# Weight conversion in 192 paced pieces, keys and values of a head pair in one row, and extra filler work at the end of a row of units

## The edit

The conversion of an expert is cut from two large transfers into 24 (128 rows of `w1` or `w2` each), 192 in all, each of them held back until a given step of attention has been reached; they are spread evenly from the first step of row 1 to the first step of unit 60 of 64. Their innermost run is 512 elements. The biases are copied at the end in two transfers. Keys and values of a head pair and a group of 512 tokens lie side by side in one HBM tensor and one buffer, and a unit has one load in place of two. The fillers are dealt out with 13.5 units of weight (a projection of eight matmuls weighs 27) more at step `LAG` of each unit, just ahead of its first values matmuls, and correspondingly less elsewhere.

```diff
-CONVERT = ((), (0,), (1,), (2,), (3, 4), (5,), (6, 7))
-    k_hbm = dscr("k_hbm", [8, 128, N], BF16)
-    v_hbm = dscr("v_hbm", [8, 128, NT, 2 * VP], BF16)
+    kv_hbm = dscr("kv_hbm", [8, 128, NG, KVC], BF16)      # KVC = 512 + 8 * VP
-    k_buf = where.put("k_buf", [128, 2, N], BF16)
-    v_buf = where.put("v_buf", [128, 2, NT, 2 * VP], BF16)
+    kv_buf = where.put("kv_buf", [128, 2, NG, KVC], BF16)
...
-        per_unit = sum(weight(item) for item in todo) / (share * (n1 - n0 - (8 if qc else 0)))
-        here = n0
+        edge = {unit0[8 * qc + f] + LAG: 13.5 for f in range(8)}
+        total = sum(weight(item) for item in todo)
+        per_unit = (total - 13.5 * 8 * share) / (share * (n1 - n0 - (8 if qc else 0)))
+        here, room_left = n0, per_unit
         for item in todo:
-            here = max(here, first.get(item, n0))
+            if here < first.get(item, n0):
+                here, room_left = first[item], per_unit + edge.get(first[item], 0)
             for i in range(8):
-                n = min(int(here), n1 - 1)
+                while room_left <= 0 and here < n1 - 1:
+                    here += 1
+                    room_left += per_unit + edge.get(here, 0)
+                n = here
                 put(pe_at, n, k, i)
-                here += weight(item) / 8 / per_unit
+                room_left -= weight(item) / 8
...
-        e.dma_start(k_buf[:, par, 0:(qc + 1) * 512], k_hbm[fc, :, 0:(qc + 1) * 512]).then_inc(s_kv[par], 16)
-        e.dma_start(v_buf[:, par, 0:4 * (qc + 1), :], v_hbm[fc, :, 0:4 * (qc + 1), :]).then_inc(s_kv[par], 16)
+        e.dma_start(kv_buf[:, par, 0:qc + 1, :], kv_hbm[fc, :, 0:qc + 1, :]).then_inc(s_kv[par], 16)
...
-        for qc in range(NG):
-            e.wait_ge(s_xb, 16 * (qc + 1))
-            ...
-                for ex in CONVERT[qc]:
-                    convert(e, ex)
+        add_bias(e, 0)
+        qc = 1
+        for i in range(NE * 24):
+            n = CONVERT_FROM + i * (CONVERT_TO - CONVERT_FROM) // (NE * 24)   # unit0[8], unit0[60]
+            if n >= unit0[8 * qc + 8] - 8:
+                add_bias(e, qc)
+                qc += 1
+            e.wait_ge(s_s, 2 * n)
+            convert(e, i // 24, i % 24)
...
-        e.dma_start(w1_hbm[sl, 0:4 * HFF].bitcast(BF16).rearrange("p (c h) -> p c h", h=HFF),
-                    w1[ex].rearrange("(c p) h -> p c h", p=128)).then_inc(s_cv, 16)
-        (the same for w2, and the two biases)
+        if i < 8:
+            to, rows_in = w1_hbm[sl, i * HFF // 2:(i + 1) * HFF // 2], w1[ex, i * 128:(i + 1) * 128, :]
+        else:
+            i -= 8
+            to, rows_in = w2_hbm[sl, i * DM // 2:(i + 1) * DM // 2], w2[ex, i * 128:(i + 1) * 128, :]
+        e.dma_start(to.bitcast(BF16).rearrange("p (s h) -> p s h", h=512),
+                    rows_in.rearrange("p (s h) -> p s h", h=512)).then_inc(s_cv, 16)
```

More of the change, by code:

```diff
@@ L22 @@
 RING = 10
+KVC = 512 + 8 * VP
 NKS = 3
@@ L387, in landed @@
         return 16 * n
-    NCV = 4 * NE
+    NCV = 24 * NE + 2
+    CONVERT_FROM, CONVERT_TO = unit0[8], unit0[60]
     def sync_prog(e):
@@ L402, in sync_prog @@
         e.wait_ge(s_ones, 1)
[L403 to L406, removed]
+        e.dma_start(kv_hbm[:, :, 0, :].rearrange("f p c -> p f c"), kv_buf[:, 0]).then_inc(s_kv0st, 16)
         load_x(e, 3)
@@ L428, in transfer @@
             e.wait_ge(s_fc, fill_no["k", c, f] + 1)
-            e.dma_start(k_hbm[f, :, c * 512:(c + 1) * 512], k_stage[:, m % NKS, :]).then_inc(s_kst[m % NKS], 16)
+            e.dma_start(kv_hbm[f, :, c, 0:512], k_stage[:, m % NKS, :]).then_inc(s_kst[m % NKS], 16)
         elif what == "v":
             e.wait_ge(s_fc, fill_no["v", 4 * a + 3, 1] + 1)
-            e.dma_start(v_hbm[:, :, 4 * a:4 * a + 4, :].rearrange("f p t c -> p f (t c)"),
+            e.dma_start(kv_hbm[:, :, a, 512:KVC].rearrange("f p c -> p f c"),
                         v_stage[:].rearrange("p f t c -> p f (t c)")).then_inc(s_vst, 16)
@@ L459, in load_kv @@
         if fc == 0:
-            e.wait_ge(s_kv0st, 32)
+            e.wait_ge(s_kv0st, 16)
             for i in range(NKS):
@@ L492, in gpsimd_prog @@
         e.wait_ge(s_cst, 112)
-        for qc in range(NG):
-            e.wait_ge(s_xb, 16 * (qc + 1))
-            for qt in range(4):
-                e.tensor_tensor(x2_sb[:, qt, :], x2_sb[:, qt, :], bo_sb[:], ALU.add).then_inc(s_xbo, 1)
-            if qc < NG - 1:
-                for ex in CONVERT[qc]:
-                    convert(e, ex)
+        add_bias(e, 0)
[7 more added lines that the diff above has]
+            convert(e, i // 24, i % 24)
+        for qc in range(qc, NG):
+            add_bias(e, qc)
+        for table, at, bias in ((w1_hbm, 4 * HFF, b1_l), (w2_hbm, 8 * DM, b2_b)):
+            e.dma_start(table.rearrange("(e p) c -> p e c", p=128)[:, :, at:], bias.rearrange("e p c -> p e c")
+                        ).then_inc(s_cv, 16)
         last_row, last_token = e.to_reg(NE * 128 - 1), e.to_reg(N - 1)
@@ L537, in gpsimd_prog, with convert, add_bias @@
                                  bounds_check=last_token, oob_is_err=False).then_inc(s_out[t % NROW], 16)
-    def convert(e, ex):
+    def convert(e, ex, i):
         sl = slice(ex * 128, (ex + 1) * 128)
-        e.dma_start(w1_hbm[sl, 0:4 * HFF].bitcast(BF16).rearrange("p (c h) -> p c h", h=HFF),
-                    w1[ex].rearrange("(c p) h -> p c h", p=128)).then_inc(s_cv, 16)
[L544 to L547, removed]
+        if i < 8:
[5 more added lines that the diff above has]
+                    rows_in.rearrange("p (s h) -> p s h", h=512)).then_inc(s_cv, 16)
+    def add_bias(e, qc):
+        e.wait_ge(s_xb, 16 * (qc + 1))
+        for qt in range(4):
+            e.tensor_tensor(x2_sb[:, qt, :], x2_sb[:, qt, :], bo_sb[:], ALU.add).then_inc(s_xbo, 1)
     def fetch_rows(e, t):
@@ L619, in scores @@
             qc, fc, par = u // 8, u % 8, side(u)
-            at = fc * 512 + kb * 128 if u < 8 else kb * 128
+            chunk, at = fc if u < 8 else kb // 4, kb % 4 * 128
             if n == unit0[u]:
@@ L623, in scores @@
                 if u >= 8:
-                    e.wait_ge(s_kv[par], 32 * kv_loads(u))
+                    e.wait_ge(s_kv[par], 16 * kv_loads(u))
             if n >= 2:
@@ L628, in scores @@
                 hs = slice(h2 * 64, h2 * 64 + 64)
-                e.matmul(PS01[:, n % 2, h2, d * 128:512], k_buf[hs, par, at:at + 128],
+                e.matmul(PS01[:, n % 2, h2, d * 128:512], kv_buf[hs, par, chunk, at:at + 128],
                          q_buf[hs, qc % 2, fc, d * 128:512], start=True, stop=True).then_inc(s_s, 1)
@@ L633, in weighted @@
             u, kb, d = units[n]
-            at = 4 * u + kb if u < 8 else kb
+            chunk, at = u if u < 8 else kb // 4, 512 + kb % 4 * 2 * VP
             e.wait_ge(s_exp, n + 1)
@@ L640, in weighted @@
             for h2 in range(2):
-                v = v_buf[:, side(u), at, h2 * VP:h2 * VP + 65]
+                v = kv_buf[:, side(u), chunk, at + h2 * VP:at + h2 * VP + 65]
                 for qt in range(d, 4):
@@ L724, in vector_prog @@
         own = Steps(e, s_dve)
+        first_values = kv_buf[:, 0, :, 512:KVC].rearrange("p f (t c) -> p f t c", t=4)
         def stat1(p):
@@ L758, in take @@
                 c = a // 4
-                to = v_stage[:] if c else v_buf[:, 0].rearrange("p (f t) c -> p f t c", f=8)
+                to = v_stage[:] if c else first_values
                 if c >= 2:
@@ L765, in take @@
                 if a == 0:
-                    to = k_buf[:, 0, j * 512:(j + 1) * 512]
+                    to = kv_buf[:, 0, j, 0:512]
                 else:
@@ L830, in vector_prog @@
         for b in range(2):
-            e.memset(v_buf[:, 0, :, b * VP + 64:(b + 1) * VP], 1.0)
+            e.memset(first_values[:, :, :, b * VP + 64:(b + 1) * VP], 1.0)
             i = e.memset(v_stage[:, :, :, b * VP + 64:(b + 1) * VP], 1.0)
```

## The program it belongs to

```python
x = x + attn(layernorm(x), Wq, Wkv, Wo, bo)      # 16 heads of 64, causal softmax, then @ Wo + bo
x = x + moe(layernorm(x), Wr, br, W1, b1, W2, b2)
# moe: p = softmax(tokens @ Wr + br); e = argmax(p); gate = p[e]      (8 experts)
#      gate * (relu(tokens @ W1[e] + b1[e]) @ W2[e] + b2[e])          W1[e] 1024x2048, W2[e] 2048x1024
```

## Baseline

| | value |
|---|---|
| time, median of 3 | 2499.91 us (2478.02 to 2571.76) |
| the profiled execution: its time | 2452.74 us |
| its span (slowest core) | 2451.0 us |
| PE busy | 1922.5 us (78%) |
| ACT busy | 1236.3 us (50%) |
| DVE busy | 684.0 us (28%) |
| POOL busy | 311.7 us (13%) |
| chain that ended last | PE 47%, DMA 21%, ACT 16%, DVE 7%, issue 7% |
| of it: v_buf<-v_hbm, k_hbm<-k_stage | 12%, 6% |
| values matmuls (L644), first and last start | 113.8 and 1756.1 us |

### Profiler output for the unedited kernel

The page is one execution under the profiler, slowest core; times in us unless marked ns, Lnnn a source line. Parts: engine busy times, 40 slices in busy tenths (PEclk is TensorE's granted clock), DMA queues, the critical chain, the costliest instruction groups (busy, mean ns, idle before and its releaser), DMA issues.

```text
span 2451.0 us, 54152 instructions; the slowest of 8 cores (2381.2 to 2451.0 us)
## 1 busy us (share of the span) xinstructions
PE 1922.5 (78%) x20458; PEld 1154.1 (47%) x20610; DVE 684.0 (28%) x1399; ACT 1236.3 (50%) x1842; POOL 311.7 (13%) x295
## 2 busy tenths in 40 slices
PE   1787458568868857895988698888749999999997
PEld 0344224334434423452445344554436667767775
DVE  2355225224323321331233111120252222222222
ACT  0033226337647735784888688989602222222222
POOL 2000200200200200010001000010013333333321
PEclk9899779889979968997999899998969999999999
DMA  9322883882892699949615999241336555565540
GB/s 202 88 79 79 148 138 116 150 141 88 179 169 92 151 144 167 176 139 139 158 74 148 140 163 169 90 157 71 130 120 233 189 184 192 194 233 188 183 154 23
DMA packets 111943, 354.10 MB, mean 144 GB/s; under 512 B 18768, under 2 KB 35536, under 8 KB 102224
## 3 DMA queue, kind: packets, MB, share of 16 engines
q0 software_dynamic: 59824, 190.51, 38.0%
q1 hardware_dynamic: 51584, 151.20, 20.7%
q10 hardware_dynamic: 288, 8.92, 0.9%
HBM read 661.49 MB, written 134.55 MB: 325 GB/s over the span
## 4 chain that ended last, share of the span: by engine, by line
PE 47%; DMA 21%; ACT 16%; DVE 7%; issue 7%; ACTq 0%; DVEq 0%; another core or an unknown queue 0%; SPq 0%; POOLq 0%
ACT pT_sb L1029 16%; DMA v_buf<-v_hbm 12%; PE PS L703 12%; PE PO L718 11%; DMA k_hbm<-k_stage 6%; PE PS L629 6%; PE PO L644 5%; DMA x_g<-x_in 2%; PE PB L595 2%; PE PA L590 2%; PE PB L590 2%; PE PA L595 1%; PE PB L599 1%; DVE bn_sb L730 1%; PE PA L593 1%
## 5 line engine op out<-in xcount | busy, mean ns | idle before, releaser
L1029 ACT ACTIVATE pT_sb<-PS 128x1024 bf16<-128x1024 f32 (+3 forms) x1152 | 1047.1, 966 | 607.3 <-PE PS L629 587.5
L629 PE MATMUL PS<-q_buf,k_buf 64*128 64x512 bf16 (+3 forms) x2304 | 452.2, 386 | 233.8 <-DMA v_buf<-v_hbm 193.5
L644 PEld LDWEIGHTS PO<-v_buf,pT_sb 128*128 128x128 bf16 x8448 | 404.6, 100 | 317.1 <-issue 179.3
L644 PE MATMUL PO<-v_buf,pT_sb 128*128 128x65 bf16 x8448 | 467.6, 197 | 94.9 <-DVE attn_tm L826 65.9
L629 PEld LDWEIGHTS PS<-q_buf,k_buf 64*128 64x128 bf16 x2304 | 120.0, 93 | 309.6 <-issue 256.1
L496 POOL TENSOR_TENSOR x_sb<-x_sb,bo_sb 128x1024 f32<-128x1024 f32 x32 | 74.2, 2349 | 1396.7 <-DMA x_sb<-x_in 1396.7
L1053 ACT ACTIVATE h_buf<-PS,w_even 128x128 bf16<-128x128 f32 x320 | 89.7, 374 | 245.4 <-PE PS L703 157.9
L812 DVE TENSOR_TENSOR pT_sb<-pT_sb,tri_s 128x256 bf16<-128x256 bf16 x256 | 71.7, 295 | 459.9 <-ACT pT_sb L1029 459.6
L1053 ACT ACTIVATE h_buf<-PS,w_odd 128x128 bf16<-128x128 f32 x320 | 89.7, 374 | 215.5 <-PE PS L703 135.6
L703 PE MATMUL PS<-xT_sb,w_even 128*128 128x128 bf16 x2560 | 154.1, 220 | 10.5 <-issue 9.3
L703 PE MATMUL PS<-xT_sb,w_odd 128*128 128x128 bf16 x2560 | 152.0, 219 | 9.4 <-issue 9.4
(11 more groups left out here) (157 smaller groups left out, 1533.7 us busy)
## 6 DMA issues: line engine op xcount, KB each, us to landing
w_hbm<-w POOLq DMA_DIRECT2D x16, 4096.0 KB, 87.5
x_g<-x_in SPq DMA_DIRECT2D x16, 1024.0 KB, 12.4
x_sb<-x_in SPq DMA_DIRECT2D x8, 2048.0 KB, 10.7
row_hbm<-x_sb SPq DMA_DIRECT2D x8, 2048.0 KB, 7.8
v_buf<-v_hbm SPq DMA_DIRECT2D x8, 1056.0 KB, 8.0
row_hbm<-xn_tm SPq DMA_DIRECT2D x8, 1024.0 KB, 5.3
k_buf<-k_hbm SPq DMA_DIRECT2D x8, 1024.0 KB, 5.2
v_hbm<-v_stage SPq DMA_DIRECT2D x7, 1056.0 KB, 9.4
```

The source lines that it names most:

```text
L629: e.matmul(PS01[:, n % 2, h2, d * 128:512], k_buf[hs, par, at:at + 128], q_buf[hs, qc % 2, fc, d * 128:512], start=True, stop=True).then_i ...
L644: i = e.matmul(PO[:, h2, qt, 0:65], pT_sb[:, n % NPT, h2, qt * 128:(qt + 1) * 128], v, start=n == unit0[u] and qt == 0, stop=n == unit0[u ...
L1029: e.activation(pT_sb[:, n % NPT, :, d * 128:512], PS01[:, n % 2, :, d * 128:512], AF.Exp).then_inc(s_exp, 1)
```

## Measured

The kernel now needs 8.2% less time.

| | before | after |
|---|---|---|
| time, median of 4 | 2488.97 us (2464.12 to 2571.76) | 2283.93 us (2265.11 to 2408.71) |
| the profiled execution | 2452.74 us | 2269.35 us |
| its span (slowest core) | 2451.0 us | 2267.7 us |
| last values matmul starts, mean of the 8 cores | 1742.0 us | 1551.9 us |
| from there to the end of the span, mean | 682.9 us | 684.2 us |

After to before is 0.918, with an interval of 0.902 to 0.934: faster. Disturbed executions are left out of that ratio.

A forecast was written before the change was run, and what follows sets the result against it. Attention, about 1756 of 2451 us, was taken as paced by TensorE waiting on loads, normalization and staged keys. Gains of 140, 15 and 45 us sum to 200, less 40 coming back: 2490 to 2330 us, range 2240 to 2430.

The forecast's parts named there:

- The long waits for keys and values are collisions with 4 MB conversion transfers: Attention, TensorE's 13 waits for key and value loads: spreading the conversion was to take away 140 of 193.5 us.
- A piece takes about 4 us of nearly 8: Conversion during attention: one 340 KB piece in nearly 8 us, done in about 4, instead of loads queueing against 8 MB.
- 15 of 20.4 us for the staged keys: Attention, TensorE's waits for staged keys: spreading the conversion was to take away 15 of 20.4 us.
- 45 of 65.9 us by the extra filler: End of a unit: 1.6 us more filler before the first values matmuls hides 45 of 65.9 us of normalization waits.
- 40 us come back: Attention: 40 us of the gain lost to busy ScalarE in late rows, loads always meeting conversion, and less clock for TensorE.
- The sum, from 2490 us: Whole kernel: 200 us gained in attention, 40 us given back, taking 2490 us to 2330 us.
- The strongest other side: Conversion in attention: 512-element runs cost DMA more, 56 loads each some 5 us late; about 2560 us; slower by over 2%: 0.04.
- The expert stage stays as it is: Stage behind attention: no change in its time was expected.

## Looking back

### Why the prediction came out right, and where its sum was off

The main cause of the measured outcome: the weight conversion no longer runs in bursts. With the paced conversion alone in the kernel before (and the copies of the biases, 0.5 MB of 8.9 MB a burst, moved to the end), attention ended 147.9 us earlier (1594.1 in place of 1742.0 us, mean of the cores) and the whole took 0.935 of the time; the entire change ends attention 190.1 us earlier and takes 0.918. "Ends" is here the start of the last values matmul, and waits are those of TensorE, both as means of the eight cores.

- **The long waits for keys and values are collisions with 4 MB conversion transfers; 140 of 193.5 us go.** Right, and the largest term was sized well: the mean over the cores fell from 181.3 to 46.7 us, by 134.6. In the trace of the kernel before the two queues get equal numbers of packets through (285 and 286 in 10 us), the conversion holding 91.5% of the engines and a store of 1 KB packets 10.7%; so what shares the engines with a burst moves bytes by the size of its packets. A load of 264 KB took 30.0 us beside a burst, 8.3 in the median.
- **A piece takes about 4 us of nearly 8, so a load shares with one or two pieces.** Half right. Pieces took 5.2 us (256 KB) and 11.1 us (512 KB) to land, and one was issued every 6.5 us (192 from 185 to 1424 us). That they are small matters only because they are paced: 192 pieces in bursts ended attention at 1666.9 us, no better than 4 MB transfers in bursts (1661.3), and sixteen 4 MB transfers evenly spread ended it at 1599.5 us against 1551.9 with the 192. The prediction ran the two together; spread alone gives 62 us, small pieces on top of it 48.
- **15 of 20.4 us for the staged keys.** Right: 19.6 to 5.6 us; the store of 128 KB lands in 4.7 us in place of 18.8.
- **45 of 65.9 us by the extra filler.** The wait it aims at fell by 38.0 us (68.2 to 30.2). But 8.7 us came up as waits for the exponentials and 4.3 as waits for staged keys, and with the filler alone taken out attention was 31.8 us longer. A filler that covers one wait brings the next one nearer.
- **The single load was given no term of its own.** Beside bursts it is worth 46.9 us (1742.0 to 1695.1 with it alone, the copies of the biases taken out of the bursts along with it); beside a paced conversion only 10.4 (1594.1 to 1583.7), which is little beside the spread of the cores (1561.0 to 1619.8). The waits that it eases are mostly gone by then. The gains don't add: 148 for pacing, 10 for the single load behind it, 32 for the filler behind both, make the 190.
- **40 us come back, by ScalarE in the late rows, by loads that now always meet some conversion, and by a clock granted less to a TensorE that rests less.** This is the term that failed, and most of the distance from 2330 us to the measured 2283.93 us. On the whole nothing came back: three waits fell by 187 us and attention by 190. ScalarE took a little: the waits for exponentials rose by 7.1 us over all of attention. In the last row it is indeed the limit: there the waits for the normalization fell from 10.6 to 7.1 us, those for exponentials rose from 21.3 to 24.9, and the row took 250.0 us before and 250.1 after. But the kernel before had no wait for a load in that row, so little of the 200 us was to be won there. Loads did meet pieces, in the last row up to its middle, and TensorE did not wait for them there (0.0 us); the load of 2080 KB lands in 12.5 us, where its two parts took 8.0 and 5.2. And the clock goes the other way: from 120 us to the end of attention its mean was 0.89 before and 0.935 after. In the kernel before, a wait of 23.8 us left the granted clock at 0.54 (the lower level) for the next 4 us and a matmul of 512 columns at 464 ns in place of 258. The Trainium skill ("TensorE: Matmul & The Clock Gate", section "HAM oscillation — how this bites in real kernels") describes a kernel whose waits for DMA throttle the array anew at every tile; the wait of 23.8 us in this trace agrees.
- **The sum, from 2490 us.** Without the 40 us it is 2290 us, and that this lies so near 2283.93 is luck in part. The three terms add up to 200 us and measured 187; the medians differ by 205 us where attention gained 190, the rest being scatter of the expert stage and of the executions; and no row or time shows 2490 us as the start (the median was 2499.91 us then and 2488.97 at the end).
- **The strongest other side, shorter runs of 512 elements that make conversion dearer**, did not happen: the trace has the same packets in both kernels (16,384 of 2048 bytes, and about 9,200 of 4096), none of the 1024 bytes that 512 elements are. The runs lie next to each other in memory, which is likely why.
- **The expert stage stays as it is.** Right as a mean (682.9 and 684.2 us). It is also the noise of the measure: one die takes up to 90 us longer in it than the other. With the single load alone attention was 46.9 us shorter and the time 2463.03 us beside 2471.69.

What stays open: about 10 of the 190 us are in no wait that the profile names; the faster clock after fewer waits is likely, but was only read, not isolated. Nor was it tried how much of the remaining 46.7 us of waits for loads is still due to conversion. The largest part, 21.3 us in row 5, is on core 3 one wait of 15.4 us: from 940 to 970 us a load of 1560 KB takes 23.5 us beside a load of 2 MB and a store of 1 MB in its own queue, which holds 57.4% of the engines, the conversion 40.5%.

### What to carry to other kernels

A background transfer that has slack should be given out against the progress of the foreground, not in bursts; cutting it into pieces without pacing them changed nothing here (1666.9 and 1661.3 us). Read the waits that it causes by their length and their number: few and long ones at one consumer, with a saturated DMA share beside them, were collisions here, and taking them away raised the granted clock rather than lowering it. Look also at the stage that another engine already fills: there is nothing to win (the last row stayed at 250 us). Price parts of a change that attack the same wait in order, not each by itself.

### What the runs showed of the hardware

- Beside a conversion burst the two queues got equal numbers of packets through the engines (414 and 418 in 20 us, 285 and 286 in 10 us, 421 and 422 with longer load packets); so the queue with 1 KB packets got 10.7% of the engines beside 91.5% for the one with 4 KB.
- In a wait of TensorE of 23.84 us the granted clock was 0.58 in the mean (323 to 347 us), and the first microseconds of work behind it still ran near the lower level: 0.54 from 347 to 351 us, 1.00 from 351 us.
- In the expert stage cores of one die took some 20 to 90 us longer than those of the other in each of the eight kernels profiled (at the most 663 to 669 us beside 725 to 751, with sixteen paced transfers), now on one die, now on the other; in the slow one TensorE's matmuls on the first weights of an expert have idle time of some 15 to 62 us in all that the profile puts down to no releaser. The cause was not looked for.
